# A two-layer graph network: products by zeros between dense products, and ten chunks' rows fetched by SyncE

## The chip, the cores and the metric

The kernel runs on one core of one Trainium2 chip. The metric is the device time of one execution in microseconds; the median of three runs before the change is 2099.8 us (2098.43 to 2100.88).

## The reference

There are 6250 nodes with 64 features and 200000 edges, sorted by destination. The first layer mixes four basis weights per edge type (32 types), weights each edge and sums at the destination; the second is a weighted mean over neighbours and the node itself. Both have a residual and a layer norm.

```python
# layer 0
coeff = w_comp[etype]
h_src = h[src]
msg_b = jnp.einsum('ei,bio->ebo', h_src, weight)
msg = jnp.einsum('ebo,eb->eo', msg_b, coeff) * edge_norm[:, None]
agg = jax.ops.segment_sum(msg, dst, num_segments=N)
relu(agg + bias)
# layer 1, with a loop of weight 1 at each node
deg = jax.ops.segment_sum(ew, dst, num_segments=N)
norm = deg_inv[dst] * ew
msg = norm[:, None] * (x @ W)[src]
out = jax.ops.segment_sum(msg, dst, num_segments=N) + b
# both
x = _layernorm(x + layer(x))
```

## The kernel before

Edges are cut into chunks of 128, chunks into groups of 8 (`CH`), groups into iterations of 3 (`U`); there are 65 iterations (`ITERS`) and a tail of 3 chunks. A step is one group: step `i * U + s`. What follows is the path `early == 1`, which these inputs take.

For layer 0, POOL fetches the 128 source rows of each chunk by one indirect DMA (`gather_group`, L732) into one of three buffers (`gathered_rows`, one for each `s`). Before the first gather of a group it waits for the group's indices, which ScalarE writes (`index_group`, L836) once TensorE has read the buffer's last contents, that is the group three before (`rows_read`). TensorE multiplies the rows by factors made by VectorE (`sum_parts`, L1175, called by `sum_rows`), ScalarE copies the parts out (`copy_part`, L882), TensorE places them (`place_parts`, L1187), and VectorE adds them up. TensorE also looks up the coefficients of edge types (`look_up_coefs`, L1138) from masks that VectorE compares (`compare_types`, L1742).

For layer 1 the kernel builds dense blocks beforehand: for each chunk three products (`sum_chunk`, L1152) over 245 or 343 columns into one of four banks, three seam products of 49 columns (L1162) into the next bank, and a copy by ScalarE (L952) into `blocks_out`. After 24 chunks SyncE stores the block to `block_table` (`store_block`, L649). TensorE runs its steps in a written order: from iteration 5 (`FIRST_REGULAR`) on, step (i, s) has two dense chunks, `sum_rows` of the group two steps back, three dense chunks, `place`, three dense chunks, then what else is due and `look_up`. In iterations 11, 20, 29, 39, 48 and 57 (`TURNED_AT`) a batch of nodes is finished for layer 1; from then on blocks shrink, and partial sums are taken and stored too (`store_partial`, L655).

SyncE runs its queue in program order, once per iteration i: the type loads of iteration i + 2 (`load_types`, L636, four DMAs), which wait for the compares of iteration i; `fetch_rows(i)`; from iteration 12 the partial store; and the block store of iteration i, which waits for its 24 copies. `fetch_rows` takes the rows of one chunk off POOL's hands: the last chunk of iterations 7, 11, 15 and 19 (`FETCHED`). It reads 16 byte offsets at a time into registers (L621) and issues one DMA of 256 bytes per row (L625) into `fetched_rows`, spread over the four iterations up to the chunk's own, 24, 40, 32 and 32 rows. TensorE waits for all 128 before the `sum_rows` of that group.

After the last gather there follow the rest of the visits to stored blocks, the transforms and the second norm.

Of the kernel before, what the change touches and what calls it, by code (L numbers as in the profile page):

```python
# [31 lines left out]
D = 64  # L32
R = 32
B = 4
P = 128
CH = 8
U = 3
# [32 lines left out]
NODES_OF = [OWN] * (DENSE - 1) + [SPREAD]  # L70
LAST_BANK = (DENSE - 1) % 4
ROUND = 12582912.0

# [15 lines left out]
BANKS = 4  # L89
FETCHES = 4  # L90
FETCH_UNTIL = TURNED_AT[1] + 2
FETCHED = [i for i in range(FETCHES, FETCH_UNTIL) if i % FETCHES == FETCHES - 1]
FETCHED_ROWS = (24, 40, 32, 32)
REGISTERS = 16
# [67 lines left out]
def gnn_two_layers(nc, x, src, dst, etype, eweight, w0, w_comp, bias0, w1, bias1, out):  # L162
# [17 lines left out]
    with ctx:  # L180
        def sb(name, shape, dt=f32):
            return ctx.enter_context(nc.sbuf_tensor(name, shape, dt))
# [4 lines left out]
        def sem(name):  # L187
            return ctx.enter_context(nc.semaphore(name))
# [11 lines left out]
        n_further = sb("n_further", [P, 1])  # L200
        no_node = sb("no_node", [P, P], bf16)
        over_of = sb("over_of", [P, 2])
# [29 lines left out]
        listed_rows = offsets_room[32:32 + len(FETCHED), 0:P]  # L232
        fetched_rows = sb("fetched_rows", [P, D])
        LO_WORDS, NODE_WORDS, KEY_WORDS = 3 * PAIRS * P, PAIRS * KEYS, DENSE_CHUNKS // 2
# [174 lines left out]
        bytes_listed = sem("bytes_listed")  # L409
        rows_fetched = [sem(f"rows_fetched{r}") for r in range(2)]  # L410
        types_hot = sem("types_hot")
# [159 lines left out]
        def _(sp):  # L571
# [38 lines left out]
            def fetch_rows(i):  # L610

                m, v = divmod(i, FETCHES)
                if m < 1 or m > len(FETCHED):
                    return
                n = m - 1
                if v == 0 and n:
                    sp.wait_ge(rows_read, FETCHED[n - 1] * U + U + FREE)
                first = sum(FETCHED_ROWS[:v])
                for r in range(first, first + FETCHED_ROWS[v], REGISTERS):
                    end = min(r + REGISTERS, first + FETCHED_ROWS[v])  # L620
                    _, found = nc.values_load_multi_w_load_instructions(  # L621
                        listed_rows[n:n + 1, r:end], engines=[mybir.EngineType.SP], min_val=0, max_val=(N - 1) * D * 4,
                        skip_runtime_bounds_check_because="sources are rows of x, as the reference takes them")
                    for p, at in zip(range(r, end), found):
                        sp.dma_start(fetched_rows[p:p + 1, :].bitcast(u8), x_bytes[:, bass.ds(at, D * 4)]).then_inc(rows_fetched[n % 2], 16)  # L625

# [425 lines left out]
        def _(pe):  # L1052
# [88 lines left out]

            def sum_chunk(b, h, j):

# [7 lines left out]
                for w in range(3):  # L1151
                    last = nc.tensor.matmul(main, lo_hot[:, w, j // 2, :, j % 2], node_hot[:, j // 2, 0:values, j % 2],  # L1152
                                            start=(j == 0 and w == 0), stop=(w == 2), skip_group_check=True)
                    if w == 0 and (j == LAST_BANK or b == 0 and j < LAST_BANK):

                        nc.tensor.matmul(dense_ps[j % 4][:, values:values + TILES], no_node[:, :], no_node[:, 0:TILES],
                                         start=False, stop=True, skip_group_check=True)
                last.then_inc(dense_summed, 1)
                if j < DENSE - 1:
# [5 lines left out]
            def sum_parts(step, s, q, use, chunks, count, fetched=None):  # L1165

                pe.wait_ge(rows_gathered[s], use)
                if fetched is not None:
                    pe.wait_ge(rows_fetched[fetched % 2], (fetched // 2 + 1) * P * 16)
                pe.wait_ge(factors_ready, step + 2)  # L1170
                pe.wait_ge(part_copied, step + 1)
                for c in range(chunks):
                    lane, k = c % QUAD * LANE, c // QUAD
                    rows = fetched_rows[:, :] if fetched is not None and c == chunks - 1 else gathered_rows[:, s, c, 0:D]
                    last = nc.tensor.matmul(parts_ps[lane:lane + LANE, D * k:D * k + D], chunk_factors[:, q, c, :],  # L1175
                                            rows, start=True, stop=True)
                last.then_inc(rows_read, count)
# [127 lines left out]
            with pe.If(early == 1):  # L1305
# [28 lines left out]
                for i in range(FIRST_REGULAR, ITERS):  # L1334
                    turns = TURNED_AT.index(i) if i in TURNED_AT else None
                    turned = TURNED_AT.index(i - 1) if i - 1 in TURNED_AT else None
                    taken = turned_before(i - 1)
                    for s in range(U):
                        step = i * U + s
                        j0, of_last = DENSE_OF[s].start, divmod(step - 2, U)  # L1340
                        for j in range(j0, j0 + 2):
                            sum_chunk(i, i, j)

# [7 lines left out]
                        for j in range(j0 + 2, j0 + 5):  # L1351
                            sum_chunk(i, i, j)
                        place(*of_last, step % 2)
                        for j in range(j0 + 5, j0 + CH):
                            sum_chunk(i, i, j)

# [834 lines left out]
```

## Time and profile before

| what | value |
|---|---|
| median of three runs | 2099.8 us |
| the profiled execution, its time | 2099.81 us |
| the profiled execution, its span | 2097.5 us |
| mean granted TensorE clock | 0.867 of full speed |
| PE busy | 1524.5 us (73%) |
| DVE busy | 1284.1 us (61%) |
| ACT busy | 855.2 us (41%) |
| POOL busy | 1495.5 us (71%) |

PE is TensorE, DVE VectorE, ACT ScalarE, POOL GpSimd, SP SyncE. A name with q, as SPq, is the engine's own sequencer, which issues DMAs; these are not counted as busy. The span is the time from the first to the last instruction.

### The profile page before, as it was taken

The numbers are of one execution on the slowest core, as the hardware profiler recorded it, in microseconds if no ns is written. First come the engines' busy times: TensorE is split into PE (matmuls) and PEld (weight loads), VectorE is DVE, ScalarE is ACT, GpSimd is POOL, SyncE is SP. The second block draws the span as 40 slices with busy tenths as digits, with TensorE's granted clock in tenths as the row PEclk, the third lists the DMA queues.
The fourth block names the chain that finished last, engine by engine and source line by source line (L and its number), as shares of the span: only waits on it lengthen the run. The fifth ranks groups of instructions, "written<-read, shape, count | busy, mean of one in ns | idle before, by whom it ended". The sixth has DMA issues, their size and how long they took to land.

```text
span 2097.5 us, 61003 instructions
## 1 busy us (share of the span) xinstructions
PE 1524.5 (73%) x22006; PEld 1236.0 (59%) x22006; DVE 1284.1 (61%) x3584; ACT 855.2 (41%) x2162; POOL 1495.5 (71%) x1589
## 2 busy tenths in 40 slices
PE   4785556666576767777776787778787878888876
PEld 3554444544455556555655666567666767777775
DVE  7876555755566565566556665565766556656344
ACT  4563433433344344344434353443543434444111
POOL 6777777777777777777777777777777777777410
PEclk8887877887788888888988999898989989999887
DMA  5544433443434454454444445453544444554891
GB/s 130 153 146 146 138 125 115 137 133 125 133 90 144 146 155 126 147 157 140 118 139 135 138 133 154 140 157 111 137 126 134 132 136 137 162 163 140 326 322 24
DMA packets 190196, 301.53 MB, mean 144 GB/s; under 512 B 65654, under 2 KB 121899, under 8 KB 183759
## 3 DMA queue, kind: packets, MB, share of 16 engines
q1 hardware_dynamic: 93832, 168.05, 22.5%
q0 software_dynamic: 50112, 51.41, 12.7%
q10 hardware_dynamic: 45959, 78.20, 12.4%
q8 instruction: 178, 2.92, 0.6%
q14 instruction: 115, 0.94, 0.1%
HBM read 188.19 MB, written 109.32 MB: 142 GB/s over the span
## 4 chain that ended last, share of the span: by engine, by line
POOL 57%; issue 23%; PE 10%; DVE 4%; DMA 3%; ACT 1%; ACTq 1%; POOLq 1%; DVEq 0%; SPq 0%
POOL gathered_rows L732 56%; DMA gathered_rows<-in_x,idx 2%; PE sums_ps L1250 1%; PE coefs_ps L1272 1%; PE node_ps L1152 1%; DVE first_room L1735 1%; PE sums_ps L1302 1%; PE types_ps L1152 1%; PE sums_ps L1175 1%; PE dense_ps L1152 1%; PE sums_ps L1152 1%; DMA x_table<-x_nodes 1%; PE coefs_ps L1239 1%; PE sums_ps L1272 1%; PE sums_ps L1187 1%
## 5 line engine op out<-in xcount | busy, mean ns | idle before, releaser
L732 POOL DMA_INDIRECT gathered_rows<-in_x,idx x1559 | 1475.8, 947 | 481.6 <-issue 470.1
L1175 PE MATMUL sums_ps<-gathered_rows,chunk_factors 128*32 128x64 f32 x3118 | 98.5, 253 | 430.6 <-issue 214.2
L1735 DVE TENSOR_TENSOR first_room<-first_room,dve_ps 128x1024 bf16<-128x1024 bf16 x585 | 365.3, 680 | 0.0
L1175 PEld LDWEIGHTS sums_ps<-gathered_rows,chunk_factors 128*32 128x32 f32 x3118 | 63.2, 124 | 446.3 <-issue 224.4
L952 ACT COPY room<-dense_ps 128x294 f32 x390 | 168.8, 433 | 305.9 <-PE dense_ps L1152 257.1
L1757 DVE TENSOR_TENSOR dve_ps<-coefs_ps,edges 128x32 f32<-128x32 f32 x196 | 38.8, 198 | 350.5 <-PE coefs_ps L1138 342.9
L882 ACT COPY parts<-sums_ps 128x128 f32<-128x128 f32 x196 | 52.0, 265 | 492.2 <-PE sums_ps L1175 475.8
L1729 DVE TENSOR_TENSOR first_room<-dve_ps,first_room 128x1960 bf16<-128x1960 f16 (+2 forms) x260 | 238.8, 939 | 0.0
L952 ACT COPY room<-node_ps 128x294 f32 x390 | 168.8, 433 | 171.1 <-PE node_ps L1152 56.0
L1152 PE MATMUL dense_ps<-first_room 128*128 128x245 bf16 x1170 | 216.6, 298 | 26.3 <-DVE first_room L1735 25.7
L1152 PE MATMUL sums_ps<-first_room 128*128 128x245 bf16 (+1 forms) x1170 | 231.6, 309 | 0.0
L1152 PE MATMUL types_ps<-first_room 128*128 128x245 bf16 x1170 | 226.2, 309 | 0.0
L1152 PE MATMUL node_ps<-first_room 128*128 128x245 bf16 x1170 | 210.6, 291 | 0.0
L1814 DVE TENSOR_TENSOR acc_room<-acc_room,sums_ps 128x88 f32 x196 | 47.9, 245 | 253.8 <-PE sums_ps L1187 243.0
L952 ACT COPY room<-sums_ps 128x294 f32 (+1 forms) x390 | 171.5, 440 | 70.8 <-ACT room L952 50.3
L952 ACT COPY room<-types_ps 128x294 f32 x390 | 168.9, 433 | 70.9 <-ACT room L952 50.0
L1272 PE MATMUL coefs_ps<-acc_room,x_nodes 128*64 128x107 f32 x2646 | 172.3, 263 | 0.0
L1272 PEld LDWEIGHTS coefs_ps<-acc_room,x_nodes 128*64 128x64 f32 x2646 | 146.2, 138 | 15.9 <-issue 11.1
L1239 PE MATMUL coefs_ps<-room,x_nodes 128*64 128x107 f32 x2604 | 133.4, 256 | 9.9 <-ACT x_nodes L892 7.6
L1162 PEld LDWEIGHTS node_ps<-carry_hot,first_room 128*128 128x128 bf16 x1170 | 84.9, 105 | 92.0 <-ACT room L952 76.4
L1162 PE MATMUL node_ps<-carry_hot,first_room 128*128 128x49 bf16 x1170 | 100.7, 195 | 47.5 <-ACT room L952 47.1
L1724 DVE TENSOR_TENSOR first_room<-dve_ps,first_room 128x1024 bf16<-128x1024 f16 x195 | 133.2, 683 | 1.4 <-PE dense_ps L1152 0.4
(313 smaller groups left out, 2555.6 us busy)
## 6 DMA issues: line engine op xcount, KB each, us to landing
acc_room<-block_table ACTq DMA_DIRECT2D x189, 374.5 KB
block_table<-room SPq DMA_DIRECT2D x11, 2621.5 KB
type_rows<-in_edge_type SPq DMA_DIRECT2D x260, 96.0 KB
gathered_rows<-in_x,idx POOLq DMA_INDIRECT x1559
block_table<-room SPq DMA_DIRECT2D x9, 2247.0 KB
block_table<-room SPq DMA_DIRECT2D x9, 1872.5 KB
first_room<-block_table SPq DMA_DIRECT2D x42, 374.5 KB, 7.1
block_table<-room SPq DMA_DIRECT2D x10, 1498.0 KB
```

The lines of the kernel that those rows point to most:

```text
L732: pool.indirect_dma_start(gathered_rows[:, s, j, 0:D], None, rows, bass.IndirectOffsetOnAxis(ap=idx[:, s, j:j + 1], axis=0)).then_inc(rows ...
L882: nc.scalar.copy(parts[:, q, :, :], parts_ps[:, 0:QUADS * D].rearrange("p (k f) -> p k f", f=D)).then_inc(part_copied, count)
L952: nc.scalar.copy(blocks_out[:, h % 2, :, bass.ds(offset, nodes)], dense_ps[j % 4][:, 0:nodes * TILES].rearrange("p (w h) -> p h w", h=TILE ...
L1152: last = nc.tensor.matmul(main, lo_hot[:, w, j // 2, :, j % 2], node_hot[:, j // 2, 0:values, j % 2], start=(j == 0 and w == 0), stop=(w = ...
L1162: nc.tensor.matmul(seam, lo_hot[:, w, j // 2, :, j % 2], carry_hot[:, j // 2, :, j % 2], start=(w == 0), stop=(w == 2), skip_group_check=True)
L1175: last = nc.tensor.matmul(parts_ps[lane:lane + LANE, D * k:D * k + D], chunk_factors[:, q, c, :], rows, start=True, stop=True)
L1239: last = nc.tensor.matmul(partial_ps[side:side + D, :], x_nodes[:, t, 1:D + 1], blocks_out[:, h % 2, t, :], start=(t < 2), stop=(t >= done ...
L1272: last = nc.tensor.matmul(to[side:side + D, :], x_nodes[:, k * BATCH + t, 1:D + 1], unit_tiles[v][:, t, :], start=(not with_partial and t ...
L1724: nc.vector.tensor_tensor(lo_hot[:, 2, q0:q1, :, :], compared(P), keys(lo_key, P), ALU.is_equal).then_inc(lo_hots_ready, 1)
L1729: nc.vector.tensor_tensor(node_hot[:, a:e, 0:values, :], key_iota[:, 0:values, :].unsqueeze(1).to_broadcast([P, e - a, values, 2]), of_pai ...
L1735: last = nc.vector.tensor_tensor(lo_hot[:, w, q0:q1, :, :], lo_hot[:, 2, q0:q1, :, :], part_of_weights(w), ALU.mult)
L1814: last = nc.vector.tensor_tensor(acc0[:, :, bass.ds(node, WIN)], acc0[:, :, bass.ds(node, WIN)], sums_ps[s][:, 0:HALF * WIN].rearrange("p ...
```

## The change

Between the three dense products of a chunk, in iterations 5 to 19 (6 to 20, counted from 1), TensorE multiplies a column of zeros by 190 columns of zeros and adds the result to the first row of the same bank: two such products per chunk, three for one chunk of each group. `no_node`, which holds the zeros, grows from 128 to 190 columns.

SyncE fetches the last chunk of iterations 3, 5, ..., 21, ten in all, 64 rows in each of the iterations 2 to 21. `fetched_rows` has two buffers in turn, and their completion counts four semaphores in turn, so the wait for the buffer is for an earlier reading. POOL's loop over fetched chunks has bodies of two iterations, not four, and leaves out one gather in each.

```diff
+FILL = 190
-FETCHES = 4
+FETCHES = 2
+FETCH_SEMS = 4
+SPACED_UNTIL = TURNED_AT[1]
 FETCH_UNTIL = TURNED_AT[1] + 2
 FETCHED = [i for i in range(FETCHES, FETCH_UNTIL) if i % FETCHES == FETCHES - 1]
-FETCHED_ROWS = (24, 40, 32, 32)
+FETCHED_ROWS = (64, 64)
...
-        fetched_rows = sb("fetched_rows", [P, D])
+        fetched_rows = sb("fetched_rows", [P, 2, D])
...
-                if v == 0 and n:
-                    sp.wait_ge(rows_read, FETCHED[n - 1] * U + U + FREE)
+                if v == 0 and n >= 2:
+                    sp.wait_ge(rows_read, FETCHED[n - 2] * U + U + FREE)
...
-                        sp.dma_start(fetched_rows[p:p + 1, :].bitcast(u8), x_bytes[:, bass.ds(at, D * 4)]).then_inc(rows_fetched[n % 2], 16)
+                        sp.dma_start(fetched_rows[p:p + 1, n % 2, :].bitcast(u8), x_bytes[:, bass.ds(at, D * 4)]).then_inc(rows_fetched[n % FETCH_SEMS], 16)
...
+            def space_out(to):
+                nc.tensor.matmul(to[0:1, 0:FILL], no_node[:, 0:1], no_node[:, :], start=False, stop=False, skip_group_check=True)
...
+                    if w < 2:
+                        for _ in range((spaces + 1 - w) // 2):
+                            space_out(main)
...
-                    pe.wait_ge(rows_fetched[fetched % 2], (fetched // 2 + 1) * P * 16)
+                    pe.wait_ge(rows_fetched[fetched % FETCH_SEMS], (fetched // FETCH_SEMS + 1) * P * 16)
...
+                    spaces = [2, 2, 2, 2, 2, 3, 2, 2] if i < SPACED_UNTIL else [0] * CH
...
-                            sum_chunk(i, i, j)
+                            sum_chunk(i, i, j, spaces[j - j0])
```

## Rows read from the trace of the kernel before

**Rows 1.** The chain that ended last: shares of the span by engine.

```profile
POOL 57%; issue 23%; PE 10%; DVE 4%; DMA 3%; ACT 1%; ACTq 1%; POOLq 1%; DVEq 0%; SPq 0%
```

**Rows 2.** Costliest groups: count, busy us, mean ns, idle before and what ended it.

```profile
L732 POOL DMA_INDIRECT gathered_rows<-in_x,idx x1559 | 1475.8, 947 | 481.6 <-issue 470.1
```

**Rows 3.** Line L732: idle of POOL ended by ScalarE's index copy, us, times.

```profile
  ACT idx L836: 11.5, 17
```

**Rows 4.** Timeline of POOL (start us, duration us, instruction), with 79 gathers left out.

```profile
199.29 0.94 POOL L732 DMA_INDIRECT gathered_rows<-in_x,idx  x1 [0.31 <-issue]
...
299.16 0.95 POOL L732 DMA_INDIRECT gathered_rows<-in_x,idx  x1 [0.30 <-issue]
```

**Rows 5.** Waits of PE from 165 to 610 us: total us, times, longest us.

```profile
PE sums_ps L1175 <- DMA gathered_rows<-in_x,idx: 126.5, 29, 9.3
PE sums_ps L1175 <- issue: 37.5, 8, 9.3
```

**Rows 6.** Timeline: rows of (21,2) read, indices of (22,2), its first gather.

```profile
673.11 0.43 PE L1175 MATMUL sums_ps<-gathered_rows,chunk_factors 128*32 128x64 f32 x16 [1.11 <-DMA gathered_rows<-in_x,idx]
...
673.88 0.20 ACT L836 CAST idx<-edges 128x8 int32<-128x8 f32 x1
...
690.58 0.95 POOL L732 DMA_INDIRECT gathered_rows<-in_x,idx  x1 [0.30 <-issue]
```

**Rows 7.** Timeline of PE after 9 us of idling: dense products, then seam products.

```profile
251.09 0.80 PE L1152 MATMUL types_ps<-first_room 128*128 128x245 bf16 x3
251.69 0.33 PE L1162 MATMUL sums_ps<-carry_hot,first_room 128*128 128x49 bf16 x3
```

**Rows 8.** Busy time by engine from 165 to 610 us; then clock, DMA share, GB/s.

```profile
165.00:610.00 445.00, 275.94 (x3643) 219.43 (x3644) 258.52 (x661) 182.20 (x475) 336.48 (x357) 0.79 0.40 126
```

**Rows 9.** Timeline of SyncE's queue, iterations 8 to 10.

```profile
260.88 1.79 SPq L636 DMA_DIRECT2D type_rows<-in_edge_type  x4
263.98 8.60 SPq L625 DMA_DIRECT2D fetched_rows<-in_x  x24
...
294.45 15.50 SPq L625 DMA_DIRECT2D fetched_rows<-in_x  x40
310.00 0.36 SPq L649 DMA_DIRECT2D block_table<-room  x1
317.11 1.79 SPq L636 DMA_DIRECT2D type_rows<-in_edge_type  x4
320.18 11.61 SPq L625 DMA_DIRECT2D fetched_rows<-in_x  x32
```

**Rows 10.** Timeline of SyncE's queue, in iterations 11 and 12.

```profile
361.67 12.06 SPq L625 DMA_DIRECT2D fetched_rows<-in_x  x32
...
393.51 0.36 SPq L655 DMA_DIRECT2D partial_table<-partials  x1
393.92 0.42 SPq L649 DMA_DIRECT2D block_table<-room  x1
```

**Rows 11.** DMA issues: count and size of block stores, iterations 0-10 and 11-19.

```profile
block_table<-room SPq DMA_DIRECT2D x11, 2621.5 KB
block_table<-room SPq DMA_DIRECT2D x9, 2247.0 KB
```

**Rows 12.** Timeline of SyncE's queue, iterations 0 to 3.

```profile
73.92 0.36 SPq L649 DMA_DIRECT2D block_table<-room  x1
74.32 5.61 SPq L636 DMA_DIRECT2D type_rows<-in_edge_type  x4
92.73 0.34 SPq L649 DMA_DIRECT2D block_table<-room  x1
93.12 5.26 SPq L636 DMA_DIRECT2D type_rows<-in_edge_type  x4
...
123.55 1.76 SPq L636 DMA_DIRECT2D type_rows<-in_edge_type  x4
```

**Rows 13.** Timeline of PE: the fetched chunk's group of iteration 11 read.

```profile
374.75 0.37 PE L1175 MATMUL sums_ps<-gathered_rows,chunk_factors 128*32 128x64 f32 x11 [2.85 <-DMA gathered_rows<-in_x,idx]
```

More of the change, by code:

```diff
@@ L200, in gnn_two_layers @@
         n_further = sb("n_further", [P, 1])
-        no_node = sb("no_node", [P, P], bf16)
+        no_node = sb("no_node", [P, FILL], bf16)
         over_of = sb("over_of", [P, 2])
@@ L409, in gnn_two_layers @@
         bytes_listed = sem("bytes_listed")
-        rows_fetched = [sem(f"rows_fetched{r}") for r in range(2)]
+        rows_fetched = [sem(f"rows_fetched{r}") for r in range(FETCH_SEMS)]
         types_hot = sem("types_hot")
@@ L1140, in look_up_coefs, with sum_chunk @@
                 last.then_inc(coefs_ready, count)
-            def sum_chunk(b, h, j):
+            def space_out(to):
+                nc.tensor.matmul(to[0:1, 0:FILL], no_node[:, 0:1], no_node[:, :], start=False, stop=False, skip_group_check=True)
+            def sum_chunk(b, h, j, spaces=0):
                 n = b * DENSE + j
@@ L1154, in sum_chunk @@
                     if w == 0 and (j == LAST_BANK or b == 0 and j < LAST_BANK):
-                        nc.tensor.matmul(dense_ps[j % 4][:, values:values + TILES], no_node[:, :], no_node[:, 0:TILES],
+                        nc.tensor.matmul(dense_ps[j % 4][:, values:values + TILES], no_node[:, 0:P], no_node[:, 0:TILES],
                                          start=False, stop=True, skip_group_check=True)
+                    if w < 2:
+                        for _ in range((spaces + 1 - w) // 2):
+                            space_out(main)
                 last.then_inc(dense_summed, 1)
@@ L1173, in sum_parts @@
                     lane, k = c % QUAD * LANE, c // QUAD
-                    rows = fetched_rows[:, :] if fetched is not None and c == chunks - 1 else gathered_rows[:, s, c, 0:D]
+                    rows = fetched_rows[:, fetched % 2, :] if fetched is not None and c == chunks - 1 else gathered_rows[:, s, c, 0:D]
                     last = nc.tensor.matmul(parts_ps[lane:lane + LANE, D * k:D * k + D], chunk_factors[:, q, c, :],
@@ L1351, in _ @@
                         for j in range(j0 + 2, j0 + 5):
-                            sum_chunk(i, i, j)
+                            sum_chunk(i, i, j, spaces[j - j0])
                         place(*of_last, step % 2)
                         for j in range(j0 + 5, j0 + CH):
-                            sum_chunk(i, i, j)
+                            sum_chunk(i, i, j, spaces[j - j0])
                         use_coefs(step)
```

## The prediction, made before the change was run

> Iterations are counted from 0, as in the code; (i, s) is group s of iteration i; times are those of the profiled execution.
>
> **What bounds the kernel now.** I read the chain of waits by engine first: POOL has 57% of the span, and "issue", time in which an engine waits for nothing that the profile shows, 23% [rows 1]. The costliest groups say what POOL does: 1559 gathers of one chunk's rows each, busy 1475.8 us, with 481.6 us of gaps before them, 470.1 of these "issue" [rows 2]. The line's own view leaves 11.5 us of waiting for indices, in 17 places of 1559 [rows 3]. The timeline gives the pitch: 80 gathers lie between the starts at 199.29 and 299.16 us, 1.248 us each [rows 4]. An iteration has 24, so POOL's pace is 30.0 us, 28.7 with one gather fewer. The other engines follow: between 165 and 610 us TensorE waits 126.5 + 37.5 us ahead of the products that read gathered rows [rows 5], over 45 steps 3.6 us of every 10; 6.4 us are left as a step's work. The indices of a group are made when the group three before it has been read, and lie ready long ahead: those of (22,2) were complete at 673.88 + 0.20 us and first used at 690.58, 16.5 us later [rows 6]. What delays the reading of a group by less than that costs nothing; what delays it by more stops POOL, and lasts to the end.
>
> **Gathers taken away.** Ten chunks (the last of iterations 3, 5, ..., 21), not four (7, 11, 15, 19), leave POOL's list: 6 x 1.248 = 7.5 us. If POOL never stops for it, all that hangs on its last gather comes 7.5 us earlier.
>
> **Products by zeros.** 17 more per step, 45 steps (iterations 5 to 19), 765 in all, each of 190 columns. The trace has none of this shape (one column of weights). Near rows: three products of 245 columns started at 251.09 and the next kind at 251.69, 0.20 us each, with the clock at its lower level, 1.2 GHz, after 9 us without work [rows 7]; scaled to 190 columns that is 0.155 us. Upper bound: 17 x 0.155 = 2.6 us per step. Lower bound: nothing, where they stand in time that TensorE spent waiting. The waits hold 3.6 us per step on average, and the 16.5 us cover single steps that lack them, so I take 0. Without that cover they would cost the 2.6 us a step. That they raise the granted clock (0.79 of full speed in this stretch [rows 8]) would earn nothing either, as TensorE is not the one waited for.
>
> **SyncE's new work.** This decides. Per iteration SyncE issues, in this order, four type loads, some rows (24, 40, 32, 32 in iterations 4 to 19), from iteration 12 a partial store, and the block store. Afterwards it is 64 rows in every iteration from 2 to 21. A block store stands behind all 64, and the next type loads stand behind the block store.
>
> Its parts: the loads take 1.79 us, and the first row starts 263.98 - 260.88 - 1.79 = 1.31 us after them [rows 9]. 24 rows (batches of 16 and 8) take 8.60 us in the same view's row, 40 rows (16, 16, 8) 15.50: together 64 rows with three register loads between batches, as four batches of 16 have, 24.1 us. Two of 32 rows would be 2 x 11.61 and another register load, up to 24.4. I take 24.25. Then come 0.05 us to the store (310.00 - 294.45 - 15.50 [rows 9]), and where there is a partial store, 393.92 - 393.51 = 0.41 us more [rows 10].
>
> An iteration would so take 0.40 (store to loads) + 1.79 + 1.31 + 24.25 + 0.05 = 27.8 us, under POOL's (30.0 + 28.7) / 2 = 29.4. But that holds only for loads issued well after a store. 7.1 us after a store of 2621.5 KB they took 1.79 us (310.00 to 317.11 [rows 9, 11]). Twice they were issued 0.4 us after one, at 74.32 and 93.12 us, and took 5.61 and 5.26 us [rows 12]. From the store's start to the end of the loads that is 6.01 and 5.65 us, mean 5.83: SyncE is held, I infer, until the store is nearly out. With 27.8 of 29.4 us filled, loads do come right behind the store, the hold makes the next store later still, and there is no way back:
>
> 5.83 + 1.31 + 24.25 + 0.05 = 31.44 us an iteration, more than POOL's 29.4 and than the 30.0 of before. From iteration 12 on the store ahead of the loads is 2247.0 KB [rows 11]; scaled, the hold is 5.0 us, with the partial store 31.0 us in all. Bounds: the smaller hold and 24.1 give 31.1, the larger and 24.4 give 31.8; if the hold shrinks in the new order, the lower end is the 27.8 without any.
>
> **The sum.** Iteration 2's loads at 93.12 are held already: 93.12 + 5.26 + 1.31 + 24.25 + 0.05 = 124.0 us for its store. Iteration 3's loads were free to go at 123.55 [rows 12], so SyncE is late from there on. The stores of 3 to 11 follow after 9 x 31.44 = 283.0 us, those of 12 to 21 after 10 x 31.0 = 310 us: 717.0. The last fetched row is issued 0.46 us before that. What follows a last row is seen at iteration 11, where it came last of all that was waited for: SyncE ended at 361.67 + 12.06 = 373.73 [rows 10], TensorE read at 374.75 after 2.85 us of waiting [rows 13], 1.02 us later. So (21,2) is read at 717.6, against 673.11 [rows 6]. The indices of (22,2) are complete 0.97 us after that, as before (674.08 - 673.11), and POOL starts its gathers some 0.3 us later: 718.8, against 690.58. From there all gathers are as before, and with them all that follows. The saved gathers are in this number already, since it is an absolute time. 718.8 - 690.58 = 28.2 us later: 2099.81 + 28.2 = **2128 us**. The profiled 2099.81 is the median of the runs shown, 2099.8.
>
> Nothing else lets SyncE catch up: its loads wait for type compares that VectorE makes about one step ahead of TensorE, and with POOL stopped TensorE finds the rows of two more groups in hand after each late reading and does them in some 6.4 us a step, so these compares come before SyncE is free. The wait for the second row buffer asks for a reading three iterations back.
>
> **Rivals.**
> (a) SyncE keeps up: faster. It decides from a hold under 3.8 us from the store's start (31.44 - 29.4 = 2.0 less). For it: at 7.1 us there was none, and both held ones lie before 100 us. Against it: the same store and the same loads, twice alike. Then POOL doesn't stop and the 7.5 us count: 2099.81 - 7.5 = 2092.3, or up to 3 us more if iteration 3's rows, landing at 124.4 + 1.79 + 1.31 + 24.25 + 1.0 = 152.8 us, find less cover so early.
> (b) No change: the hold ends up between, SyncE runs 0.1 to 0.6 us per iteration behind POOL, and over 19 iterations this eats the 7.5 us: 2096 to 2104.
> (c) TensorE becomes the one waited for. It decides from 9.8 us a step (29.4 / 3); 6.4 + 2.6 is 9.0, so it needs another 0.8, from banks that ScalarE empties later. At 10.3 us: 45 x 0.5 - 16.5 = 6 us against the 7.5, 2098; at 11 us 38 us, 2130. Against: the waits and the ready indices [rows 5, 6].
> (d) The transfers count and not their issue. The same bytes move, so 2099.8 as before. Against: POOL's pitch is steady while the transfers' share is 0.40 [rows 4, 8]. The Trainium skill has the rule for it in "DMA: Bandwidth & Descriptors", section "Issuing engines are not separate DMA queues": transfers begun by SyncE, ScalarE or GpSimd end on the same 16 engines, and beginning them on several saves only the sequencer's time, usually small beside the transfer. By that rule nothing would be gained; the trace disagrees about "small", with 1.248 us of POOL per gather.
> (e) The zeros don't lift the clock. Possible, and worth nothing in time here.
>
> **How the numbers follow.** Held SyncE 0.64, (a) 0.26, (b) 0.04, (c) 0.04, (d) 0.02. The likeliest's own range is 2112 to 2142: 19 iterations at 0.35 us either way are 7 us, and as much again for the hold after smaller stores. Alone it would leave out a third, so the low end goes on to (a), with 1 us below it: 2091 to 2142. About 0.2% (4 us) is what a measurement here can tell from no change. Faster 0.26; within (b, d and a part of c) 0.07; slower 0.67.
>
> **What would show it.** Right: in SyncE's timeline, type loads of over 5 us right behind each block store and iterations of 31 us up to the 21st; gaps of POOL of several us ended by ScalarE's index copy, one in every second iteration; TensorE waiting ahead of odd iterations' last group until just after SyncE's last row; then the 1.25 us pitch again. Wrong: loads of 1.8 us and POOL without gaps, which is (a); POOL's gaps behind a TensorE without waits, which is (c).

## The result and the profile after

The change makes the kernel slower: 2232.1 us median (2230.1 to 2243.7, 8 runs) against 2100.3 before (8 runs), ratio 1.0631 (95% interval 1.0613 to 1.0648), 132 us. The prediction was 2128 us in a range of 2091 to 2142: the sign and one of two mechanisms held, the size did not.

From the page of the changed kernel, the chain by engine and the line of the gathers:

```profile
POOL 36%; PE 35%; issue 20%; DVE 3%; DMA 2%; ACT 1%; ACTq 1%; POOLq 0%; DVEq 0%; SPq 0%
...
L735 POOL DMA_INDIRECT gathered_rows<-in_x,idx x1553 | 1470.9, 947 | 620.1 <-issue 457.6
```

Against [rows 1, 2], POOL's share of the chain fell from 57% to 36%, and TensorE's rose from 10% to 35%. POOL's gathers cost what they did, but the gaps before them grew from 481.6 to 620.1 us. The view of waits says what ends the additional ones:

```profile
POOL gathered_rows L735 <- ACT idx L839: 162.5, 52, 10.0
```

That was 11.5 us in 17 places [rows 3]: POOL now stops for indices, so for groups that are read too late. Its timeline shows where (start, duration, line, idle time before and what ended it):

```profile
231.46 0.94 POOL L735 DMA_INDIRECT gathered_rows<-in_x,idx  x1 [7.49 <-ACT idx L839]
...
498.63 0.94 POOL L735 DMA_INDIRECT gathered_rows<-in_x,idx  x1 [5.31 <-ACT idx L839]
...
823.44 0.94 POOL L735 DMA_INDIRECT gathered_rows<-in_x,idx  x1 [8.20 <-ACT idx L839]
```

These begin groups (6,2), (13,0) and (22,2). The same first gathers in the kernel before, (6,2), (13,0) and (22,2, at 690.58 in [rows 6]):

```profile
215.51 0.94 POOL L732 DMA_INDIRECT gathered_rows<-in_x,idx  x1 [0.30 <-issue]
...
403.42 0.94 POOL L732 DMA_INDIRECT gathered_rows<-in_x,idx  x1 [0.30 <-issue]
```

So the delay is 16.0 us at (6,2), 95.2 at (13,0) and 132.9 at (22,2), nearly the whole of the 135.3 us by which the two profiled spans differ (2232.8 and 2097.5 us). It grows in three stretches: 16.0, then 79.2, then 37.7 us. In the first and, in the main, the last, SyncE is the one waited for; its queue after the change (start, duration of the run of issues, count):

```profile
127.09 0.36 SPq L652 DMA_DIRECT2D block_table<-room  x1
127.50 4.15 SPq L639 DMA_DIRECT2D type_rows<-in_edge_type  x4
135.88 25.22 SPq L628 DMA_DIRECT2D fetched_rows<-in_x  x64
161.17 0.36 SPq L652 DMA_DIRECT2D block_table<-room  x1
...
551.42 0.42 SPq L652 DMA_DIRECT2D block_table<-room  x1
551.89 4.04 SPq L639 DMA_DIRECT2D type_rows<-in_edge_type  x4
```

From store to store an iteration is 34.1 us (161.17 - 127.09), not the 31.44 predicted. The loads are done 4.6 us after the store, not 5.83, but the first row starts 8.8 us after it, not 7.14, and the 64 rows take 25.2, not 24.25. Later the loads again stand right behind a store, and take 4.0 us.

In the middle stretch it is TensorE. The first fence has a window of the trace (its ends and length, busy time of PE, PEld, DVE, ACT and POOL with their counts, granted clock, share and rate of the DMA engines), the second TensorE's timeline (operation, operands, shapes):

```profile
205.00:480.00 275.00, 262.70 (x1842) 124.34 (x1841) 113.86 (x301) 77.10 (x200) 147.43 (x157) 0.53 0.30 94
```

```profile
229.59 0.54 PE L1185 MATMUL sums_ps<-gathered_rows,chunk_factors 128*32 128x64 f32 x11 [12.30 <-issue]
...
284.81 0.39 PE L1159 MATMUL types_ps<-first_room 128*128 128x245 bf16 x1
285.13 0.32 PE L1147 MATMUL types_ps<-no_node 128*1 128x190 bf16 x1
285.38 0.39 PE L1159 MATMUL types_ps<-first_room 128*128 128x245 bf16 x1
...
551.98 0.54 PE L1185 MATMUL sums_ps<-gathered_rows,chunk_factors 128*32 128x64 f32 x11 [8.68 <-issue]
...
636.04 0.28 PE L1159 MATMUL dense_ps<-first_room 128*128 128x245 bf16 x1
636.25 0.24 PE L1147 MATMUL dense_ps<-no_node 128*1 128x190 bf16 x1
636.43 0.28 PE L1159 MATMUL dense_ps<-first_room 128*128 128x245 bf16 x1
```

At 229.59 and 551.98 TensorE waits for fetched rows, of iterations 5 and 13; the second begins 1.0 us after SyncE's last row (550.96). Between 205 and 480 us it is busy for 262.70 of 275 us, the clock at 0.53: nearly all of it at the lower of its two levels, 1.2 GHz. A zero product there puts 0.57 us between the starts of two dense ones (284.81 to 285.38), where 0.20 us lay [rows 7]: it costs 0.37 us. At the upper level it costs 0.39 - 0.11 = 0.28 us (636.04 to 636.43; what follows a dense product of the same width starts 0.11 us behind it, as experiment 2 shows). Seventeen of them are some 6.2 or 4.7 us a step, not 2.6.

### The profile page after: what moved, and what is told of

It reads as the page before. It is cut to its first block, busy times and chain, and to the rows that moved or that the text cites. A ratio compares the mean times of both kernels' runs of the same rounds, so it can differ in the third digit from the quotient of the medians.

```text
span 2232.8 us, 64127 instructions
## 1 busy us (share of the span) xinstructions
PE 1779.0 (80%) x22771; PEld 1294.2 (58%) x22771; DVE 1285.8 (58%) x3584; ACT 856.8 (38%) x2162; POOL 1490.6 (67%) x1583
## 3 DMA queue, kind: packets, MB, share of 16 engines
q10 hardware_dynamic: 45959, 78.20, 11.5%
## 4 chain that ended last, share of the span: by engine, by line
POOL 36%; PE 35%; issue 20%; DVE 3%; DMA 2%; ACT 1%; ACTq 1%; POOLq 0%; DVEq 0%; SPq 0%
POOL gathered_rows L735 36%; PE node_ps L1159 4%; PE types_ps L1159 4%; PE sums_ps L1159 4%; PE dense_ps L1159 4%; PE node_ps L1147 2%; PE sums_ps L1197 2%; PE sums_ps L1147 2%; PE types_ps L1147 2%; PE dense_ps L1147 2%; PE sums_ps L1185 2%; PE coefs_ps L1282 2%; PE coefs_ps L1249 2%; DMA gathered_rows<-in_x,idx 1%; PE sums_ps L1260 1%
## 5 line engine op out<-in xcount | busy, mean ns | idle before, releaser
L735 POOL DMA_INDIRECT gathered_rows<-in_x,idx x1553 | 1470.9, 947 | 620.1 <-issue 457.6
L1159 PE MATMUL dense_ps<-first_room 128*128 128x245 bf16 x1170 | 253.3, 303 | 23.4 <-DVE first_room L1746 23.3
L1159 PE MATMUL sums_ps<-first_room 128*128 128x245 bf16 (+1 forms) x1170 | 268.5, 315 | 0.0
L1159 PE MATMUL types_ps<-first_room 128*128 128x245 bf16 x1170 | 260.8, 311 | 0.0
L1159 PE MATMUL node_ps<-first_room 128*128 128x245 bf16 x1170 | 249.6, 299 | 0.0
L1249 PE MATMUL coefs_ps<-room,x_nodes 128*64 128x107 f32 x2604 | 138.6, 261 | 8.8 <-ACT x_nodes L895 6.5
L1249 PEld LDWEIGHTS coefs_ps<-room,x_nodes 128*64 128x64 f32 x2604 | 128.2, 139 | 11.7 <-issue 9.5
```

Source lines behind the costliest of these rows:

```text
L735: pool.indirect_dma_start(gathered_rows[:, s, j, 0:D], None, rows, bass.IndirectOffsetOnAxis(ap=idx[:, s, j:j + 1], axis=0)).then_inc(rows ...
L1249: last = nc.tensor.matmul(partial_ps[side:side + D, :], x_nodes[:, t, 1:D + 1], blocks_out[:, h % 2, t, :], start=(t < 2), stop=(t >= done ...
```

## The experiments

Where a ratio is given, a time is the median of four or five runs; the others are one run each. The kernel before took 2096 to 2106 us beside them.

**1. Each half alone.** The first kernel drops the zeros, the second fetches as before.

```diff
-                    spaces = [2, 2, 2, 2, 2, 3, 2, 2] if i < SPACED_UNTIL else [0] * CH
+                    spaces = [0] * CH
```

> The changed kernel without the products by zeros; SyncE fetches the ten chunks. Theory A (both parts cost, each by itself): SyncE is late from iteration 2 on, with the cycles it had in the changed kernel where it was the one waited for, 33.8 us up to iteration 11 and 33.3 after. (21,2) is then read at 127.1 + 9 x 33.8 + 10 x 33.3 + 0.6 = 765 us, POOL's first gather of (22,2) starts at about 767, 76 us after that of the kernel before: 2176 us (2150 to 2190). TensorE waits for the fetched row in each odd iteration. Theory B (only TensorE at its lower clock costs, and SyncE's lateness is its consequence): without the zeros POOL never stops, 2092 to 2100 us.

Measured: 2176.7 us, ratio 1.0365 (1.0348 to 1.0383). SyncE's cycle is the changed kernel's:

```profile
125.79 0.36 SPq L652 DMA_DIRECT2D block_table<-room  x1
...
160.02 0.36 SPq L652 DMA_DIRECT2D block_table<-room  x1
```

34.2 us from store to store. Over the groups of the third stretch, (13,0) to (22,2), it loses 36.3 us (changed kernel: 37.7), and up to (6,2) 15.0 (16.0). In both the fetching loses nearly as much without any zeros, so SyncE's cycle accounts for them.

```diff
-FETCHES = 2
+FETCHES = 4
-FETCHED_ROWS = (64, 64)
+FETCHED_ROWS = (24, 40, 32, 32)
...
-        fetched_rows = sb("fetched_rows", [P, 2, D])
+        fetched_rows = sb("fetched_rows", [P, D])
```

> The kernel before with the products by zeros in iterations 5 to 19, and its own fetching of four chunks. Theory A: a zero product delays the next dense one by 0.28 us at the upper clock level and 0.37 at the lower, as in the changed kernel; 17 of them make a step 9.0 us at the upper and 13.7 at the lower level. If the clock falls at a wait for rows and then stays low to iteration 19 as it did there, 45 steps x 3.7 us less the 16.5 us of ready indices: about 150 us late, 2250; if it keeps the upper level, no loss, 2100. My number is 2200 (2140 to 2250), with steps of 13.7 us over most of the stretch. Theory B (zeros cost only behind a row that comes late): within 4 us of the kernel before.

Measured: 2173.3 us, ratio 1.0344 (1.0319 to 1.0369). Its windows:

```profile
400.00:450.00 50.00, 50.00 (x343) 26.10 (x341) 22.78 (x67) 13.13 (x36) 22.60 (x24) 0.50 0.30 101
480.00:620.00 140.00, 140.00 (x1488) 80.00 (x1486) 84.82 (x210) 60.32 (x156) 105.85 (x113) 1.00 0.40 126
```

TensorE has no gap in either. At the lower clock its steps take 13.66 us and POOL waits; at the upper one, from 473 us on, they take 9.33 us and POOL keeps its pace (105.85 us busy of 140, as before the change). Over the middle stretch this kernel loses 74.3 us, the changed one 79.2. The halves do not add up (77 + 73 against 132 us) because they overlap there: the fetching alone loses 24.5 us in that stretch, and in the changed kernel SyncE has time while TensorE needs 41 us for an iteration.

**2. Why a zero product costs that much.** Three kernels with the old fetching: 128 columns of zero weights, 32 columns, and the one-column products in two close runs.

```diff
-                nc.tensor.matmul(to[0:1, 0:FILL], no_node[:, 0:1], no_node[:, :], ...)
+                nc.tensor.matmul(to[:, 0:FILL], no_node[:, 0:P], no_node[:, :], ...)
```

> As the zeros-only kernel, but each zero product has 128 columns of weights and writes all 128 rows of the bank, still 190 columns long. If the price comes from the one column of weights, a zero product costs 0.09 us at the upper and 0.16 at the lower level, a step is at most 9.0 us, and the time is within 4 us of the kernel before. If any product put between two dense ones of a bank costs 0.28 to 0.37 us, the time is that of the zeros-only kernel.

Measured: 2101.2 us, the cheap case. At the upper clock a product of the same 190 columns puts 0.19 us between the starts of two dense ones (285.78 to 285.97): it starts 0.11 us behind the one, and the other 0.08 us behind it.

```profile
285.78 0.27 PE L1159 MATMUL types_ps<-first_room 128*128 128x245 bf16 x1
285.89 0.24 PE L1147 MATMUL types_ps<-no_node 128*128 128x190 bf16 x1
285.97 0.27 PE L1159 MATMUL types_ps<-first_room 128*128 128x245 bf16 x1
```

```diff
-                nc.tensor.matmul(to[0:1, 0:FILL], no_node[:, 0:1], no_node[:, :], ...)
+                nc.tensor.matmul(to[0:32, 0:FILL], no_node[:, 0:32], no_node[:, :], ...)
```

> The zeros alone, spread as in the change, with 32 columns of zero weights, not one (writing 32 rows). Theory A, every width other than the dense products' 128 is dear: 2173 us (2160 to 2185), as one column. Theory B, only a single column is: 2101 us (2097 to 2105), as 128 columns. Theory C, the price falls with the width: about a quarter less, 2125 to 2155 us.

Measured: 2182.4 us, theory A.

```profile
284.66 0.39 PE L1159 MATMUL sums_ps<-first_room 128*128 128x245 bf16 x1
284.97 0.34 PE L1147 MATMUL sums_ps<-no_node 128*32 128x190 bf16 x1
285.25 0.39 PE L1159 MATMUL sums_ps<-first_room 128*128 128x245 bf16 x1
```

0.59 us from dense to dense, as with one column.

```diff
-                    spaces = [2, 2, 2, 2, 2, 3, 2, 2] if i < SPACED_UNTIL else [0] * CH
+                    spaces = [17] + [0] * (CH - 1) if i < SPACED_UNTIL else [0] * CH
```

> The zeros alone (fetching as before), but all 17 of a step behind the step's first chunk, nine behind one dense product and eight behind the next, not spread. Theory A, the price is at the change between weights of 128 columns and of one: 0.11 + 0.09 us for each of two groups and 0.155 us for each product, 3.0 us a step, so that TensorE needs 13.65 - 6.2 + 3.0 = 10.5 us a step at most against POOL's 10: 2098 to 2115 us. Theory B, each one-column product costs 0.28 to 0.37 us wherever it stands: 2173 us (2155 to 2190), as spread.

Measured: 2101.2 us, theory A.

```profile
283.58 0.27 PE L1159 MATMUL dense_ps<-first_room 128*128 128x245 bf16 x1
283.78 0.90 PE L1147 MATMUL dense_ps<-no_node 128*1 128x190 bf16 x9
284.61 0.28 PE L1159 MATMUL dense_ps<-first_room 128*128 128x245 bf16 x1
```

Nine one-column products take 0.83 us together, 0.09 each. The first of them starts 0.20 us behind the dense product, where one of 128 columns starts 0.11 behind it. The price lies in the change between 128 columns of weights and 1 or 32, about 0.1 us each way, and the change of this case pays it at 32 changes a step (16 places, one with two zeros). Why a change costs time, no run shows. The Trainium skill, "TensorE: Matmul & The Clock Gate", section "Weight-path perf modes — Fast Weight Load (FWL) and DoubleRow", says that weights load fast where there are 128 of them and the type isn't FP32. In the trace the dear products are indeed those with fewer than 128 columns; but the nine in a row are cheap, so narrow weights alone do not make the price.

**3. Why it became a loss.** At the upper clock 17 products would still fit into POOL's 10 us. First fewer of them: one behind each chunk's first dense product, then twelve a step.

```diff
-                    spaces = [2, 2, 2, 2, 2, 3, 2, 2] if i < SPACED_UNTIL else [0] * CH
+                    spaces = [1] * CH if i < SPACED_UNTIL else [0] * CH
```

> The zeros alone, one column, one behind each chunk's first dense product: 8 in a step, not 17. Theory A, the loss is each product's price against the 3.6 us a step that TensorE waited before: 8 x 0.37 = 3.0 us at the lower clock, step 7.45 + 3.0 = 10.4 us against POOL's 10, and 45 x 0.4 - 16.5 = 2 us: 2099 to 2109 us. Theory B, the loss is that of a clock that stays at its lower level as soon as one-column products stand between the others, whatever their number: steps over 11.5 us, 2140 us or more.

Measured: 2103.2 us, theory A (clock 0.84 to 0.86 in the stretch).

```diff
+                    spaces = [2, 1, 2, 1, 2, 1, 2, 1] if i < SPACED_UNTIL else [0] * CH
```

> The zeros alone, one column, 12 in a step (between the 8 that cost nothing and the 17). At the lower level a step is 7.45 + 12 x 0.37 = 11.9 us, at the upper about 8. Theory A, where the products fill TensorE's step at the lower level beyond POOL's 10 us, it stays low: clock near 0.5, up to 45 x 1.9 - 16.5 = 69 us, most likely some 30 steps of them, 2125 to 2170 us. Theory B, only near full work at either level does that: 0.84 of the clock, 2099 to 2106 us.

Measured: 2096.7 us, theory B: I had put the number of products from which the clock stays down too low. Next many products of full width (33 a step), and the same 17 one-column products seven iterations later.

```diff
+                    spaces = [4, 4, 4, 4, 4, 5, 4, 4] if i < SPACED_UNTIL else [0] * CH
```

> The zeros alone (fetching as before), with 128 columns of weights, but 33 of them in a step (four behind each chunk's first two dense products, two and two, in one chunk five), so that at the clock's lower level TensorE would have 7.45 + 33 x 0.16 = 12.7 us of work a step, more than POOL's 10, and at the upper some 7.5. Theory A, a TensorE that never waits while its clock is low stays low, whatever its products' width: granted clock near 0.5 for some hundred us from iteration 6, steps of 12 us or more, 2140 to 2175 us. Theory B, the clock stays low only under one-column products: 0.84 or more, 2098 to 2105 us.

Measured: 2101.1 us, theory B; the clock was 0.91 in each of three windows from 165 to 620 us.

```diff
+                    spaces = [2, 2, 2, 2, 2, 3, 2, 2] if 12 <= i < 27 else [0] * CH
```

> The zeros alone, one column and 17 a step as in the change, but in iterations 12 to 26, not 5 to 19 (as many steps). Theory A, the low level comes with the products and lasts as they do, some 300 us from their start, steps of 13.7 us: 2173 us (2155 to 2190). Theory B, the low level belongs to the time up to about 470 us: it ends there, steps are 9.3 us afterwards, and the loss is under 35 us: 2100 to 2135 us.

Measured: 2099.6 us, beside 2096.4 for the kernel before. That is just under theory B's range, and not for its reason:

```profile
620.00:830.00 210.00, 209.89 (x2392) 127.24 (x2392) 129.63 (x339) 89.80 (x230) 158.78 (x169) 1.00 0.48 140
```

With the same products TensorE is busy for 209.89 of 210 us at the upper level, and they cost next to nothing. The clock does fall among them, at 404 and at 554 us, after TensorE has waited for rows, but both times it is back 13 us later:

```profile
404.38 0.39 PE L1159 MATMUL types_ps<-first_room 128*128 128x245 bf16 x1
...
414.33 1.69 PE L1249 MATMUL coefs_ps<-room,x_nodes 128*64 128x107 f32 x14
...
417.45 0.27 PE L1159 MATMUL node_ps<-first_room 128*128 128x245 bf16 x1
```

The dense product of 0.39 us is one at the lower level, that of 0.27 one at the upper. Between them stand 14 float32 products for the partial sums of layer 1 (the expectations call them look-ups), in one run without a zero product. Each iteration from 12 to 26 has such a run; iterations 5 to 11 have none. Whether that is what moves the kernel from one level to the other was asked in step (8,1), in the middle of the low stretch of the zeros-only kernel, and then with a whole iteration without zeros:

```diff
+            def lift(to):
+                for _ in range(14):
+                    nc.tensor.matmul(to[0:64, 0:88], no_node[:, 0:P].bitcast(f32), no_node[:, 0:176].bitcast(f32), ...)
...
+                    if w == 0 and lifted:
+                        lift(main)
```

> The zeros alone as in the change, and once, in step (8,1), 14 float32 products by zeros (64 columns of weights, 88 moving columns) behind a dense product, like the 14 float32 look-ups of (12,1) at whose start the clock rose in the three gap-free runs (471, 482 and 493 us). Theory A, such products raise the level: it rises at about 318 us, steps are 9.3 us from there on, and the loss is that of 8 steps, 8 x 3.65 - 16.5 = 13 us: 2104 to 2125 us. Theory B, it was chance or something else of that iteration (28 float32 products at 410.8 us had not raised it): low until 470 us, 2168 to 2182 us.

Measured: 2122.8 us, theory A.

```profile
284.00:288.00 4.00, 4.00 (x30) 1.87 (x30) 0.18 (x1) 1.24 (x3) 3.09 (x4) 0.50 0.15 25
288.00:292.00 4.00, 4.00 (x37) 3.58 (x36) 3.91 (x9) 0.05 (x1) 0.56 (x1) 0.75 0.09 16
...
300.00:400.00 100.00, 100.00 (x1045) 57.37 (x1042) 65.63 (x172) 43.34 (x113) 75.59 (x81) 1.00 0.39 121
```

The 14 products stand from 287.9 to 291.2 us; the clock rises there, and the one-column products that go on afterwards do not pull it down (1.00 until 515 us).

```diff
+                    nc.tensor.matmul(to[:, 0:FILL], no_node[:, 0:P], no_node[:, :], ...)
```

> As the run before, with 14 bfloat16 products by zeros of 128 columns of weights and 190 moving columns in place of the float32 ones. Theory A, only the float32 products raise the level: low until 470 us and 14 x 0.16 = 2.2 us more, 2168 to 2185 us. Theory B, any close run of products without a change of the weights' width does: up at about 318 us, 2104 to 2125 us.

Measured: 2121.2 us, theory B: bfloat16 products do it too (0.50 from 284 to 288 us, 0.97 from 288 to 292).

```diff
+                    spaces = [2, 2, 2, 2, 2, 3, 2, 2] if i < SPACED_UNTIL and i != 8 else [0] * CH
```

> The zeros alone as in the change, but none in iteration 8. Theory A, the level stays low as long as TensorE has no gap, and at 7.45 us a step it has none yet: only 3 x (13.65 - 7.45) = 18.6 us are saved, 2148 to 2162 us. Theory B, it is the one-column products themselves that keep it low: it rises in iteration 8, at about 300 us, and steps are 9.3 us afterwards: 2100 to 2125 us.

Measured: 2122.9 us, theory B.

```profile
260.00:270.00 10.00, 10.00 (x87) 5.40 (x85) 2.92 (x9) 4.03 (x10) 6.27 (x7) 0.55 0.29 87
270.00:280.00 10.00, 8.89 (x151) 6.79 (x149) 9.82 (x27) 6.31 (x17) 7.34 (x8) 1.00 0.65 242
...
320.00:330.00 10.00, 6.09 (x51) 2.85 (x50) 5.06 (x10) 2.03 (x7) 7.56 (x9) 0.68 0.71 240
330.00:360.00 30.00, 30.00 (x207) 13.77 (x206) 11.36 (x27) 8.65 (x22) 22.69 (x25) 0.50 0.36 117
```

The last zero before the pause starts at 266.53, and the clock is up by 270 us, though TensorE had been busy for 10.00 of 10 us before as well. The zeros come back with iteration 9 and the clock stays, 1.00 until 320 us. At 320 to 330 us TensorE is idle for 3.9 us, the clock falls, and among one-column products it does not come back until after 420 us. In these runs, then, the clock falls after a wait of TensorE, and among the 17 spread products of 1 or 32 columns it comes back only behind a close run of 14 others, or in an iteration without the spread ones. In the seven kernels with 17 spread products of these widths it comes back 14 times while the products are due: once in that iteration, twice behind the 14 products put in on purpose, and eleven times just after the start of a run for the partial sums (495, 566, 631 and 699 us in the changed kernel, 473 in the zeros-only one, 483 with 32 columns, 417 and 567 with iterations 12 to 26, and 532, 589 and 426 in the last three). In iterations 5 to 11 one fall therefore lasts until iteration 12, and TensorE, without gaps, needs 13.65 us a step. That is why the same products cost some 74 us there and next to nothing later.

**4. What holds SyncE.** The register load and rows ahead of the type loads, and then the block stores issued by ScalarE (both without zeros).

```diff
-                    load_types(0, i + 2, i % 2)
                     fetch_rows(i)
+                    load_types(0, i + 2, i % 2)
```

> The fetch-only kernel with SyncE's order changed: the 64 rows come ahead of the type loads, so register loads and rows stand right behind the block store. If only the type loads are held behind a store, the cycle is 0.4 + 1.2 + 25 + 1.8 + 0.5 = 28.9 us, under POOL's 29.4: 2092 to 2097 us. If whatever follows the store is held until it has drained (the register load was held 4 us behind the type loads in the changed kernel), the cycle stays 33 us or more and the time near the fetch-only kernel's, 2160 to 2185 us.

Measured: 2151.7 us, between the two cases and nearer to the second.

```profile
123.29 0.44 SPq L652 DMA_DIRECT2D block_table<-room  x1
126.82 26.98 SPq L628 DMA_DIRECT2D fetched_rows<-in_x  x64
153.84 1.94 SPq L639 DMA_DIRECT2D type_rows<-in_edge_type  x4
155.84 0.43 SPq L652 DMA_DIRECT2D block_table<-room  x1
```

Now the loads take 1.94 us, but the first row starts 3.5 us after the store and the 64 take 27.0: the cycle is 32.6 us instead of 34.2.

```diff
-                sp.dma_start(block_table[bass.ds(b * P, P), done * WB:BLK],
+                act.dma_start(block_table[bass.ds(b * P, P), done * WB:BLK],
```

> The change without the zeros, with the block stores issued by ScalarE behind its last copy of the block, and not by SyncE. Theory A, what follows a block store is held because it follows it on the same engine: SyncE's loads take 1.8 us again and its cycle is 1.8 + 1.2 + 24.9 + 0.5 = 28.4 us, under POOL's 29.4; 6 x 1.25 = 7.5 us less than before, 2092 us (2090 to 2097). Theory B, the store's transfer holds whatever is issued during it, on any engine: SyncE's cycle stays above 30 us and the time at 2165 to 2180 us. Theory C, the hold moves to ScalarE, whose register load of offsets stands next behind the store: its copies are 4 us late once an iteration, and TensorE with them; between, 2095 to 2130 us.

Measured: 2164.9 us, ratio 1.0307 (1.0293 to 1.0321): theory B. SyncE's queue and, last, the store on ScalarE's:

```profile
100.76 29.82 SPq L628 DMA_DIRECT2D fetched_rows<-in_x  x64
...
107.86 5.09 SPq L628 DMA_DIRECT2D fetched_rows<-in_x  x16
...
114.68 6.88 SPq L628 DMA_DIRECT2D fetched_rows<-in_x  x7
...
130.63 1.79 SPq L639 DMA_DIRECT2D type_rows<-in_edge_type  x4
```

```profile
113.67 0.33 ACTq L953 DMA_DIRECT2D block_table<-room  x1
```

The second and third rows are pieces of the first. Before ScalarE's store, 16 rows take 5.09 us, 0.32 each; from 1 us after it, 7 take 6.88, 0.98 each. The loads take 1.79 us again, but a cycle is still 33 us. Later in this run some batches of 64 rows have no store among them and some have two: they take 24.9 us (from 269.84) with none, 29.7 (from 133.72) with one and 33.5 (from 232.55) with two. So it is not the order within SyncE's queue: while a block's 2.6 MB move, SyncE issues slowly whatever it has to issue, and 4 to 5 us are lost per store, wherever they fall. POOL's gathers keep their 1.25 us beside the same store, with one exception of 1.36.

**5. The two parts put together otherwise, and fewer rows.**

First the changed kernel with the wide zeros of experiment 2, the fetching left as it is.

> The change whole, but the products by zeros with 128 columns of zero weights, not one, writing zeros to all 128 rows. Theory A, the price of the zeros is that of one-column weights, and the fetching costs by itself: the time of the fetching alone, 2177 us (2168 to 2184). Theory B, zeros of any width cost once TensorE also waits for the fetched rows: near the whole change, 2232 us (2215 to 2240).

Measured: 2174.8 us, theory A: with full-width zeros the changed kernel takes what the fetching alone takes, though its clock is 0.79 to 0.83 from 165 to 620 us and that of the fetching alone 0.72 to 0.78.

Then the kernel before, with its own four iterations to a chunk, for longer:

```diff
-FETCH_UNTIL = TURNED_AT[1] + 2
+FETCH_UNTIL = 48
```

> The kernel before with its own rate of fetching (one chunk in four iterations, 24 + 40 + 32 + 32 rows) kept up to iteration 47: eleven chunks leave POOL's list, not four. Theory A, SyncE keeps up as long as its rows per iteration stay near 32 (cycle well under POOL's 29.7 us), and POOL stays the bound after iteration 22: 7 x 1.25 = 8.75 us less, 2091 us (2088 to 2094). Theory B, behind iteration 22 something else sets the pace (SyncE with the partial stores and loads, or TensorE with its added products): 2098 us or more.

Measured: 2093.2 us, ratio 0.9964 (0.9950 to 0.9977): theory A.

```diff
-FETCHES = 2
+FETCHES = 3
-FETCH_UNTIL = TURNED_AT[1] + 2
+FETCH_UNTIL = 48
-FETCHED_ROWS = (64, 64)
+FETCHED_ROWS = (48, 40, 40)
```

> The change without the zeros, but one chunk in three iterations (48 + 40 + 40 rows) from iteration 5 to 47, fifteen chunks. Theory A, the loss is the sum of SyncE's cycle: 8.7 us from the store to the first row, 40 or 48 rows at 0.39 us = 15.6 to 18.7, and 0.5: 24.8 to 27.9 us, under POOL's 29.6; loads come late after the store and aren't held, POOL has no gaps, 11 x 1.25 = 13.7 us less than before, 2086 us (2083 to 2091). Theory B, the second row buffer or the more frequent fetched chunk itself costs (POOL or TensorE waits for it at any rate): slower than before, 2105 us or more.

Measured: 2085.4 us, ratio 0.9936 (0.9923 to 0.9950): theory A.

```profile
272.91 0.36 SPq L652 DMA_DIRECT2D block_table<-room  x1
286.23 1.79 SPq L639 DMA_DIRECT2D type_rows<-in_edge_type  x4
...
307.87 0.36 SPq L652 DMA_DIRECT2D block_table<-room  x1
313.83 2.33 SPq L639 DMA_DIRECT2D type_rows<-in_edge_type  x4
```

With at most 48 rows in an iteration SyncE has time left: the loads shown come 6 and 13 us after a store and take 2.3 and 1.8 us.

```diff
-FETCH_UNTIL = 48
+FETCH_UNTIL = 63
```

> One chunk in three iterations without zeros, to iteration 62 and not 47: twenty chunks, not four. Theory A, POOL stays the bound to the end: 16 x 1.248 = 20.0 us less than before, 2080 us (2076 to 2084). Theory B, in the last iterations TensorE's or SyncE's added work takes over: 2085 us or more, no better than up to 47.

Measured: 2083.5 us, ratio 0.9902 (0.9885 to 0.9918) to its own runs of before (2104.3): 20.8 us less, theory A's 20. It is the fastest here, about 1% below the kernel before; whether it beats the one to iteration 47 rests on the ratios, as the medians differ by 1.9 us only.

## Why the prediction was wrong

Two terms of the sum failed, and either alone would have put the time above the range, whose end was 2142 us: the zeros alone measured 2173.3 us, the fetching alone 2176.7.

- **Products by zeros: 0 taken, 2.6 us a step as the bound.** This is the first step that failed. In the stretch in which it decides, the change loses 79 of its 132.9 us; without the zeros the whole is 55 us less (2176.7 against 2232.1). The bound was scaled by columns from dense products among themselves [rows 7]; the weights' width, which the prediction names as the one thing that the trace doesn't have, was left without a price. It was 0.37 us each at the lower level, not 0.155.
- **Their cover.** The 3.6 us a step of waiting were there, but 6.4 us of work is a figure at a clock of 0.79 [rows 5, 8]. At the lower level it is 13.65 - 6.2, some 7.4 us; with the zeros' 6.2 the step is far over 10. That raising the granted clock "would earn nothing either" looked at one direction only: they kept it down in iterations 5 to 11, and that set the time there. Rival (c) had the right engine, given 0.04 and a price of up to 2130 us, but for another reason, banks that ScalarE empties later.
- **SyncE's cycle, 31.44 us and 31.0 from iteration 12 on.** This is the second step that failed, in size. The mechanism held: loads behind a store are held, and where only SyncE is late there is no way back. Two terms were too small. Store to first row was 7.14 (5.83 + 1.31) and measured 8.5 to 9.0 up to iteration 11: the loads were held for less than forecast, but the gap from them to the first row, in which the registers are loaded, was some 4 us and not 1.31, a figure from an iteration without a hold [rows 9]. And 64 rows were 24.25 and measured 24.9 to 25.2, but for one batch of 25.7. In the fetching alone the cycle was 33.8 us, then 33.4. Nineteen iterations of 2.4 us more are 45 of the 48.5 us by which that kernel (+76.7) exceeds the +28.2 forecast.
- **Where SyncE would be late.** (3,2) and (5,2) as forecast, with the last row 1.0 to 1.2 us before the reading. That nothing lets SyncE catch up, and the delay grows evenly up to the 21st, was wrong: from iteration 6 to 11 TensorE's 41 us an iteration left SyncE 11 to 14 us, once 23, between a store and the next loads.
- **After (22,2) all as before:** right to 2.4 us; its delay is 132.9 us, the profiled span's 135.3.
- **The signs given** told the cases apart: both that of the forecast and that of (c) are in the trace. In the outer stretches held loads stand right behind most stores, though with 4.0 to 4.8 us and not over 5; between them POOL's gaps stand behind a TensorE without waits.

## What to carry to other kernels

An operation of a form that the trace lacks is bounded by the nearest rows in every respect in which it differs, here the width of the weights beside the columns; a filler should have the shape of its neighbours. Where TensorE's spare time hides added work, work out its step at the clock's lower level too, and look stage by stage at what its neighbours are: the same 17 products cost 74 us in one stage of this kernel and next to nothing in the next. An engine that issues many small transfers needs slack for the large ones that run meanwhile, whoever issues them: up to 48 rows of 256 bytes in an iteration were free here and 64 cost 77 us.

## What the runs showed of the hardware

- Between products with 128 columns of weights, one with 1 or 32 costs 0.28 to 0.39 us; with 128, 0.08 at the upper clock; nine of one column in a row 0.09 each (all of 190 columns).
- TensorE was busy without a gap for some 270 us at the lower clock level, and also for 210 us at the upper one, with the same products: the level fell after a wait and came back behind 14 products in a close run, of bfloat16 with 128 columns of weights or of float32 with 64, or in an iteration without the narrow ones.
- While a 2.6 MB store that ScalarE had issued ran, each SyncE issue of a 256-byte row took 0.98 us and not 0.32. Right behind a store of SyncE's own, four type loads took 4.0 to 5.7 us and not 1.8. "DMA: Bandwidth & Descriptors" of the Trainium skill, section "Issuing engines are not separate DMA queues", has transfers begun by ScalarE, SyncE or GpSimd on the same 16 engines. That ScalarE's store slows SyncE fits this; the issuing time, which that section calls usually small beside the transfer, set the pace here. Why POOL's gathers are not slowed by the same store was not tried.
- Not settled: 28 float32 products of a transform, with 128 columns of weights and without a zero product among them, from 410.8 us in the kernel with the zeros alone and from 431.7 in the changed one, did not raise the clock, and no run shows why runs of 14 others did.
